# Who loads and who splits the expert weights in a graph-attention and mixture-of-experts kernel

**Trace summary.** One profiled execution on the slowest core, in us unless ns is written; L12 is line 12 of the kernel. 1 busy time (PEld: TensorE's weight loads), 2 busy tenths in 40 slices (PEclk: granted clock), 3 DMA queues, 4 the chain that ended last, 5 costly groups with the idle time before them and its releaser, 6 DMA issues.

```text
span 465.5 us, 9407 instructions
## 1 busy us (share of the span) xinstructions
PE 382.5 (82%) x2270; PEld 321.8 (69%) x2270; DVE 373.6 (80%) x1451; ACT 321.2 (69%) x715; POOL 324.5 (70%) x332
## 2 busy tenths in 40 slices
PE   1778999999988967799799999999999999992000
PEld 1666887778777855688587888888888888991000
DVE  4397889888999887998479898889888888882681
ACT  1557888888887847788478888878889886771000
POOL 3995477777777777777777777777778777776000
PEclk9989999999999995899899999999999999998555
DMA  8922344445443998499598677677676666870999
GB/s 233 356 74 70 106 144 138 145 135 144 131 123 103 169 228 308 135 308 305 213 287 276 233 255 262 231 267 258 227 245 238 237 251 219 317 309 5 381 401 300
DMA packets 66437, 102.01 MB, mean 219 GB/s; under 512 B 8685, under 2 KB 46105, under 8 KB 65360
## 3 DMA queue, kind: packets, MB, share of 16 engines
q1 hardware_dynamic: 33392, 37.03, 28.5%
q10 hardware_dynamic: 24352, 47.19, 27.2%
q0 software_dynamic: 8640, 17.19, 11.6%
HBM read 35.00 MB, written 26.40 MB: 132 GB/s over the span
## 4 chain that ended last, share of the span: by engine, by line
PE 46%; POOL 17%; issue 13%; DMA 8%; DVE 6%; ACT 5%; ACTq 2%; SPq 1%; POOLq 0%; DVEq 0%
POOL routed_rows L446 14%; PE bank L633 5%; PE bank L631 5%; PE bank L614 5%; PE bank L632 5%; PE bank L612 5%; PE bank L613 5%; DMA W2hl<-expert_out 4%; PE bank L516 4%; PE bank L538 3%; POOL expert_out L462 3%; DMA expert_out<-Wstage,out_row 3%; PE bank L579 2%; PE bank L620 2%; PE bank L529 2%
## 5 line engine op out<-in xcount | busy, mean ns | idle before, releaser
L462 POOL DMA_INDIRECT expert_out<-Wstage,out_row x142 | 163.8, 1154 | 47.1 <-issue 46.5
L446 POOL DMA_INDIRECT routed_rows<-X,slot x128 | 127.7, 998 | 49.2 <-issue 37.8
L779 ACT ACTIVATE Wstage<-bank,bT 128x512 f32<-128x512 f32 (+1 forms) x156 | 96.4, 650 | 10.9 <-DVE gTl L1298 7.7
L1298 DVE TENSOR_TENSOR gTl<-Wstage,gTh 128x1024 fp32r<-128x1024 f32 (+1 forms) x78 | 88.2, 1131 | 2.7
L612 PE MATMUL bank<-xTh,W1now 128*128 128x512 f32 (+1 forms) x156 | 62.7, 402 | 0.0
L631 PE MATMUL bank<-gTh,W2now 128*128 128x512 f32 (+1 forms) x156 | 62.3, 399 | 0.0
L1296 DVE CAST gTh<-Wstage 128x1024 fp32r<-128x1024 f32 (+1 forms) x78 | 54.6, 700 | 6.2 <-ACT Wstage L779 6.0
L614 PE MATMUL bank<-xTh,W1now 128*128 128x512 f32 (+1 forms) x156 | 59.1, 379 | 0.0
L633 PE MATMUL bank<-gTh,W2now 128*128 128x512 f32 (+1 forms) x156 | 58.9, 378 | 0.0
L728 ACT ACTIVATE Wstage<-Wstage 128x128 f32<-128x128 f32 x142 | 58.8, 488 | 0.0
L613 PE MATMUL bank<-xTl,W1now 128*128 128x512 f32 (+1 forms) x156 | 58.7, 376 | 0.0
(11 more groups left out here) (179 smaller groups left out, 812.3 us busy)
## 6 DMA issues: line engine op xcount, KB each, us to landing
W1now<-W1hl ACTq DMA_DIRECT2D x37, 512.0 KB, 3.0
W2now<-W2hl ACTq DMA_DIRECT2D x37, 512.0 KB
Wstage<-routed_rows SPq DMA_DIRECT2D x32, 268.0 KB, 3.0
adj_sb<-in_adj_dram SPq DMA_DIRECT2D x32, 256.0 KB
Wstage<-in_L_ffn_W_dram ACTq DMA_DIRECT2D x16, 256.0 KB, 5.5
W1hl<-expert_out SPq DMA_DIRECT2D x4, 1024.0 KB, 8.0
W2hl<-expert_out SPq DMA_DIRECT2D x4, 1024.0 KB, 16.2
out_dram<-X ACTq DMA_DIRECT2D x8, 512.0 KB, 7.1
```

The lines of the kernel that those rows point to most:

```text
L446: pool.indirect_dma_start(xs, bass.IndirectOffsetOnAxis(ap=slot[:, n, k:k + 1], axis=0), X[:, n, :], None).then_inc(rows_sent[0 if g < GA ...
L462: pool.indirect_dma_start(ytok, bass.IndirectOffsetOnAxis(ap=out_row[:, b, q:q + 1], axis=0), ys[:, i % YRING, q, :], None, bounds_check=S ...
L779: nc.scalar.activation(g_sb[:, c, 0:n], U[c][:, 0:n], ACT.Gelu, bias=bT[:, bass.ds(e * C + c, 1)]).then_inc(s["gelu_done"], 1)
L1298: dve.tensor_tensor(gTl[:, b, c, 0:w], g_sb[:, c, 0:w], gTh[:, b, c, 0:w].bitcast(F32), ALU.subtract).then_inc(s["g_lo"], 1)
```

**Starting point.**

| what | before |
|---|---|
| time, median of 3 runs (lowest to highest) | 467.23 us (467.14 to 467.47) |
| the profiled execution's own time; its span | 467.59 us; 465.5 us |
| busy share of PE, DVE, ACT, POOL | 82%, 80%, 69%, 70% |
| chain that ended last, by engine | PE 46%, POOL 17%, issue 13%, DMA 8%, DVE 6%, ACT 5% |
| costliest line on that chain | L446 on POOL, 14% |
| weights on POOL, each x8, mean | L431 604 ns, L432 633 ns, L434 1296 ns, L437 1334 ns |
| L1298, DVE subtraction of 128x1024 float32 | 1131 ns |
| DVE busy from 80 to 120 us | 35.25 of 40 us |
| PE busy from 160 to 200 us; from 200 to 240 us | 29.93 us; 36.82 us, of 40 each |

**Reference program.**

```python
# x (32, 256, 128), adj (32, 256, 256); all float32; 8 experts, hidden size 512, the best 2 taken
def _L0_gnn_ref(x, adj_matrix, W, a):
    h = jnp.einsum('bni,io->bno', x, W)
    e = (h @ a[:128, 0])[:, :, None] + (h @ a[128:, 0])[:, None, :]
    e = jnp.where(e >= 0, e, 0.2 * e)
    attention = jax.nn.softmax(jnp.where(adj_matrix > 0, e, -9e15), axis=2)
    return jnp.einsum('bij,bjd->bid', attention, h)

def _L0_ffn_ref(x, Wg, bg, W1, b1, W2, b2):
    xf = x.reshape(-1, 128)
    top_w, top_i = jax.lax.top_k(xf @ Wg + bg, 2)
    top_w = jax.nn.softmax(top_w, axis=-1)
    w_dense = jnp.sum(jax.nn.one_hot(top_i, 8) * top_w[..., None], axis=1)
    out = jnp.zeros_like(xf)
    for e in range(8):
        h = jax.nn.gelu(xf @ W1[e] + b1[e], approximate=False)
        out = out + w_dense[:, e:e + 1] * (h @ W2[e] + b2[e])
    return out.reshape(x.shape)

x = x + _L0_gnn_ref(_layernorm(x), adj, W, a)
x = x + _L0_ffn_ref(_layernorm(x), Wg, bg, W1, b1, W2, b2)
```

**Change tried.** The loads of the weights go from ScalarE's queue to SyncE's, one expert at a time between the loads of the adjacency. x is loaded four graphs at a time, with a semaphore for each of the eight loads, where four graphs and then single graphs shared three semaphores. GpSimd makes the high parts only; VectorE makes one low part (of W1 or of W2 of one expert) in each of the steps 1 to 16, ahead of `row_maxima`.

```diff
-            def load_x(g):
-
-                if g >= B1 + 2:
-                    sp.wait_ge(s["ln1_stats"], g - 1)
-                sp.dma_start(X[:, g * T:(g + 1) * T, 0:D], x_tiles[:, g * T:(g + 1) * T, :]).then_inc(x_in[g % 2], 16)
+            def load_x(n):
+
+                rows = slice(n * B1 * T, (n + 1) * B1 * T)
+                sp.dma_start(X[:, rows, 0:D], x_tiles[:, rows, :]).then_inc(x_in[n], 16)
...
-            sp.dma_start(X[:, 0:B1 * T, 0:D], x_tiles[:, 0:B1 * T, :]).then_inc(s["x0_in"], 16)
+            def load_weights(e):
+
+                sp.dma_start(W1s[:, e * H:(e + 1) * H], W1[e]).then_inc(weights_in[e], 16)
+                sp.dma_start(W2s[:, e * C:(e + 1) * C, :], W2_chunks[:, e * C:(e + 1) * C, :]
+                             ).then_inc(weights_in[e], 16)
+
+            load_x(0)
             sp.dma_start(Wsb[:], Wm).then_inc(s["gnn_in"], 16)
...
             load_adj(0)
-            load_x(B1)
-            load_x(B1 + 1)
+            load_x(1)
             load_adj(1)
+            load_weights(0)
...
-            load_x(AHEAD)
+            load_weights(1)
             for g in range(2, G):
-                if g + AHEAD - 1 < G:
-                    load_x(g + AHEAD - 1)
                 load_adj(g)
+                if g % B1 == 2 and g // B1 + 2 < G // B1:
+                    load_x(g // B1 + 2)
+                if g < E:
+                    load_weights(g)
...
-            def weights_lo(e):
+            def weights_hi(e):
 
                 w, o = slice(e * H, (e + 1) * H), slice(e * C, (e + 1) * C)
                 pool.wait_ge(weights_in[e], 32)
                 pool.tensor_copy(W1hl[:, e, 0, :], W1s[:, w]).then_inc(s["w1_hi"], 1)
                 pool.tensor_copy(W2hl[:, o, 0, :], W2s[:, o, :]).then_inc(s["w2_hi"], 1)
-                ready(pool, "w1_hi", e)
-                pool.tensor_tensor(W1hl[:, e, 1, :], W1s[:, w], W1hl[:, e, 0, :].bitcast(F32), ALU.subtract
-                                   ).then_inc(s["w1_lo"], 1)
-                ready(pool, "w2_hi", e)
-                pool.tensor_tensor(W2hl[:, o, 1, :], W2s[:, o, :], W2hl[:, o, 0, :].bitcast(F32), ALU.subtract
-                                   ).then_inc(s["w2_lo"], 1)
...
-            act.wait_ge(s["x0_in"], 16)
-            for e in range(3):
-                load_weights(e)
             act.wait_ge(s["ident_zero"], 1)
...
             for i in range(G + LAST):
-                for e in range(2 * i + 3, min(2 * i + 5, E)):
-                    load_weights(e)
...
+            def weights_lo(e, k):
+
+                w, o = slice(e * H, (e + 1) * H), slice(e * C, (e + 1) * C)
+                if k == 0:
+                    ready(dve, "w1_hi", e)
+                    dve.tensor_tensor(W1hl[:, e, 1, :], W1s[:, w], W1hl[:, e, 0, :].bitcast(F32), ALU.subtract
+                                      ).then_inc(s["w1_lo"], 1)
+                if k == 1:
+                    ready(dve, "w2_hi", e)
+                    dve.tensor_tensor(W2hl[:, o, 1, :], W2s[:, o, :], W2hl[:, o, 0, :].bitcast(F32), ALU.subtract
+                                      ).then_inc(s["w2_lo"], 1)
...
+                if on(i, 1, 2 * E):
+                    weights_lo((i - 1) // 2, (i - 1) % 2)
                 if on(i, 1, G):
                     row_maxima(i - 1, (i - 1) % 2)
```

More of the change, by code:

```diff
@@ L54 @@
     consts_made ident_zero gnn_in small_in wt_ps wt_sb wa_ps wa_sb wrep_ready
-    x0_in ln1_stats moments1 log1 root1 newton1a newton1b rstd1
+    ln1_stats moments1 log1 root1 newton1a newton1b rstd1
     ln2_stats moments2 log2 root2 newton2a newton2b rstd2 shift2 x_t_ps x_t_sb h_ps dst_ps h_sb relu_sb
@@ L82, in build @@
         s = {n: ctx.enter_context(nc.semaphore(n)) for n in SEMAPHORES}
-        x_in = [ctx.enter_context(nc.semaphore(f"x_in{i}")) for i in range(2)]
+        x_in = [ctx.enter_context(nc.semaphore(f"x_in{i}")) for i in range(G // B1)]
         adj_in = [ctx.enter_context(nc.semaphore(f"adj_in{i}")) for i in range(2)]
@@ L451, in _ @@
             for e in range(E):
-                weights_lo(e)
+                weights_hi(e)
             for g in range(G):
@@ L489, in transpose_x @@
             def transpose_x(g):
[L490 to L493, removed]
+                pe.wait_ge(x_in[g // B1], 16)
                 freed(pe, "x_t_sb", g, 1)
@@ L840, in stats1 @@
                 if t == 0:
[L841 to L844, removed]
+                    dve.wait_ge(x_in[g // B1], 16)
                     freed(dve, "moments1", g)
```

**Estimate beforehand.** Bound: the step from graph to graph, then GpSimd's scatter of rows, started by VectorE's first slots. Terms -3.9 - 2.5 + 3.4 = -3.0 us there, carried to the end: 464.2 us, 8 in 10 between 460.8 and 467.8.

**Effect.** Faster: a run takes 1.4% less time than it did.

The kernel after took 461.28 us (median of 4 runs, 460.14 to 462.36) against 467.35 us for the kernel before in the same comparison (467.14 to 467.91): a ratio of 0.9856, 95% interval 0.9838 to 0.9874. It is 6.1 us faster. The prediction had 3.0 us and a range whose fast end was 460.8 us; the time lies inside that range, but the gain is twice the forecast. The profiled execution has a span of 459.7 us (461.52 us as a run) against 465.5 us.

A forecast was written before the change was run, and what follows sets the result against it.

The forecast's parts named there:

- The start: ScalarE before the first graph: no longer issuing weight loads, it starts copying earlier, 3.5 to 4 us off.
- x came ahead of the weights: Loads at the start: the x chunk now precedes the weights, named beside the 3.5 to 4 us, no size of its own.
- The stretch of VectorE's small operations: VectorE before the first slots: operations stretched while GpSimd worked on weights, 3.8 us, of which perhaps 2.5 goes.
- Seven subtractions ahead of the slots: VectorE before the first slots: about 0.6 us each, 4 us added, part in waits for ScalarE; 3.4 in the sum.
- The sum at the first slots: VectorE's first slots in step 7: -3.9 - 2.5 + 3.4 = -3.0 us.
- GpSimd's scatters carry it to the end: GpSimd's 128 nearly unbroken row scatters: they carry the -3.0 us at the first slots to the end.
- the backlog hide the subtractions of steps 8 to 16: VectorE in steps 8 to 16: slots come about as fast as GpSimd takes them, so the backlog hides the subtraction.
- The way to the other side: Graph stage: VectorE passes on sixteen subtractions (9.6 us), matrix stage starts late, about 470 us; slower overall had 0.15.

**Why the prediction was half right.**

The main cause of the 6.1 us is that VectorE made the first places for rows (`slot`), from which GpSimd's backlog of 128 scatters runs, 6.5 us earlier, at 43.8 instead of 50.3 us. Two things did that: ScalarE issues no weight loads any more ahead of the first graph (3.8 us), and VectorE is no longer held up by GpSimd's subtractions of the weights (3.4 us, of which the new subtractions on VectorE took back at most 0.7). Six points of the prediction, one by one:

- *The start, 3.5 to 4 us (3.9 in the sum).* Right. The first row maximum moved from 18.55 to 14.77 us. With the weight loads given back to ScalarE alone it was at 18.27 us and the kernel took 464.92 us; with x alone loaded as before it was at 14.87 us and the kernel took 460.88 us. So it is ScalarE's issue; that x came ahead of the weights, which the prediction named beside it, shows no gain. (The copy of the transposed weight moved to 6.67 us; the prediction had its input near 6.3.) The Trainium skill, DMA: Bandwidth & Descriptors, section Issuing engines are not separate DMA queues, says that another issuing engine saves only the sequencer's time to initiate a transfer, "which is usually small relative to the DMA itself". The trace agrees on each one, 0.4 to 1.3 us against 5.5 us to landing in the kernel before; but ten of them, on the engine that the first graph waited for, delayed the first row maximum by 3.5 us and the end by 3.6 us when they were given back to ScalarE.
- *The stretch of VectorE's small operations, 2.5 us.* Too small. The six steps of the graph stage from the first row maximum to just ahead of the first slots took 31.10 us before and 27.73 us in a kernel with the loads of after and neither GpSimd's subtractions nor any on VectorE in these steps: 3.4 us. The prediction counted two groups, the negated row maxima (`nmax`) and the masks, and let 2.5 of their 3.8 us go, since GpSimd's copies remain. Between these two kernels the two groups lost 3.8 us in the six steps (3.43 to 1.16 and 3.99 to 2.44 us), and a third was stretched too: six operations of the first normalisation on eight elements a partition, 2.58 against 0.89 us. Not all of it shows, as VectorE then waited longer for ScalarE ahead of the row maxima, 9.9 instead of 6.7 us. With the loads of after and GpSimd's subtractions left in, the six steps took 32.87 us, 5.1 us more than 27.73; there the scaling and the shift of the second normalisation were held too (1.06 and 1.03 us on four elements a partition, 0.17 and 0.14 us in the kernel before). The Trainium skill, SBUF — State Buffer, section Who interferes with whom, has a lock on the port pair that VectorE and GpSimd share: a VectorE operation in a mode that uses both ports, or one with two inputs in SBUF beside a GpSimd operation that reads SBUF, contends for it, and whichever issues first keeps the pair for the whole instruction while the other is blocked. The traces agree: these small operations, when held, ended within 0.03 us of GpSimd's.
- *Seven subtractions ahead of the slots, 3.4 us.* This is the step that failed. Their length was nearly right (0.68 us each, 4.7 us for seven, where 0.6 was said), but the prediction let only "part of it" fall into VectorE's waits, 0.6 us of 4, and no row of it says how much. The runs showed nearly all: with the subtractions moved behind the first slots, the six steps were 27.73 instead of 28.45 us, and VectorE waited 9.9 instead of 5.4 us for ScalarE ahead of the row maxima. The price was 0.7 us at most; two other kernels with the subtractions in the same place, one with the loads as before and one with x alone loaded as before, took 27.62 and 27.56 us. The page before had put that waiting in view, in its line of the row maxima: 24.4 us busy behind 16.7 us of idle time, 16.3 of it for ScalarE.

```profile
L924 DVE CUSTOM_DVE_ANT_0 relu_sb<-relu_sb,bank 128x256 f32<-128x256 f32 x64 | 24.4, 417 | 16.7 <-ACT relu_sb L702 16.3
```

- *The sum at the first slots.* Forecast -3.9 - 2.5 + 3.4 = -3.0 us; measured -3.8 - 3.4 + 0.7 = -6.5 us.
- *That GpSimd's scatters carry it to the end.* Right in the main. With nothing but GpSimd's first scatter held back by 8.4 us, the kernel took 466.93 us, 5.65 us more. Of the 6.4 us by which the first scatter moved, 4.5 were left at the first expert result, since the scatters took 167.2 instead of 165.5 us from first to last start. The prediction had the backlog hide the subtractions of steps 8 to 16. The slots did stay ahead of the scatters, but seven scatters that began during such a subtraction were longer by 1.4 us in all. The landing that released VectorE was 5.5 us earlier, the end 5.8 us in the profiled execution; where that microsecond came back was not tested. In all eight kernels traced, 244.4 to 247.3 us lie between the first expert result and the end.
- *The way to the other side,* that VectorE passes all sixteen subtractions on to the graph stage (the first, one graph a step) and the kernel takes 470 us, did not come about: the last slots were made at 176.3 us instead of 182.1.

Whether the parts add up in time stays open. With the loads changed and GpSimd still making both parts, 2.6 us came off (464.92 against 467.49 us); with the split changed and the loads as before, 1.7 us (465.79); with both, 6.1 us. The intervals of the two are 3.5 and 2.9 us wide, wider than the 1.8 us that are missing. At the first slots the parts do add up: 2.4 and 3.7 us make 6.1 of 6.5 us.

**What to carry to other kernels.**

Ahead of costing an added operation by its length, look at what stands behind it in its engine's order: right in front of an instruction that waited for another engine it was nearly free here (4.7 us of subtractions for 0.7 us at most), and the page's idle column of that instruction says how much may fit. A transfer's issue costs the engine that issues it (0.4 to 1.3 us each here), and matters on the engine whose first operation everything waits for. Work moved off an engine that was not the limit can still pay, by what it did to its neighbour (3.4 us here): compare the mean of the smallest operations in a stretch with and without it.

**What the hardware showed that was not expected.**

Some of VectorE's smallest operations were held to the end of a subtraction of GpSimd, while statistics between them were not. In the kernel before (timeline: start, us, engine, what):

```profile
24.88 1.27 POOL L437 TENSOR_TENSOR W2hl<-Wstage,W2hl 128x512 fp32r<-128x512 f32 x1
...
25.28 0.89 DVE L872 SCALAR_TENSOR_TENSOR rt<-rt 128x8 f32<-128x8 f32 x1
...
28.65 0.28 DVE L847 BATCH_NORM_STATS2 stat<-X 128x6 f32<-128x128 f32 x1
28.66 1.25 POOL L437 TENSOR_TENSOR W2hl<-Wstage,W2hl 128x512 fp32r<-128x512 f32 x1
28.85 1.09 DVE L931 TENSOR_SCALAR nmax<-emax 128x2 f32<-128x2 f32 x1
```

The operation of the first normalisation on eight elements a partition, 0.15 us in a kernel without GpSimd's subtractions, ends at 26.17 us, GpSimd at 26.15 us. The negated row maximum (`nmax`) on two elements, 0.15 us elsewhere, ends at 29.94 us, GpSimd at 29.91 us; the statistics beside it keep their 0.28 us. GpSimd's copies hold VectorE too, for up to their own 0.6 us: after the change one `nmax`, at 19.65 us, still took 0.54 us beside a copy that ran from 19.56 to 20.18 us.

In the other direction, scatters of GpSimd were held by VectorE. With all sixteen subtractions of the weights moved behind the first slots (46.2 to 117.0 us), the 128 scatters took 170.4 us from first to last start. Two rows of that kernel:

```profile
65.43 0.68 DVE L828 TENSOR_TENSOR W1hl<-Wstage,W1hl 128x512 fp32r<-128x512 f32 x1
...
65.73 1.22 POOL L447 DMA_INDIRECT routed_rows<-X,slot  x1 [0.31 <-issue]
```

All eleven scatters that began during one of these subtractions took longer than 0.96 us, 1.06 to 1.38 us: by what was left of the subtraction less 0.12 to 0.14 us, 2.5 us in all. One that began at 79.14 us, 0.01 us ahead of a subtraction, kept its 0.96 us. In the kernel after, seven scatters were held so, by 1.4 us in all, and the 128 took 167.2 us. They took as long with no subtraction of the weights on VectorE at all (the loads changed, GpSimd making both parts); there six scatters that began during the 1.23 us subtractions of the second stage took 1.55 to 1.67 us, against four in the kernel before (165.5 us). So how long the row of scatters is also hangs on which operations of VectorE they happen to meet. This is read from the traces; no run was made for it alone.
